# A two-list graph layer: layer norm 2 in six chunks with zero products ahead of TensorE's work, and the second list's tile data in iterations 27 to 33

## The edit

Layer norm 2 runs in six chunks of 4, 8, 10, 10, 8 and 10 blocks; the factors of a chunk are made between the weighting and the statistics of the next. Of the last chunk VectorE makes the normalised blocks. TensorE runs 32 products with zeros after the attention loop, and 16 more after the first four blocks. The second list's counts are made two to an iteration in iterations 1 to 24, and its tile data in iterations 27 to 33.

```diff
-    LATE = 8
+    SECOND = 27
+    NORMS = [(0, 4), (4, 12), (12, 22), (22, 32), (32, 40), (40, NS)]
+    SPIN = 32
...
@@ scalar
-            with act.Fori(1, ITERS - LATE) as i:
+            with act.Fori(1, SECOND - 2) as i:
                 attention(i, False)
-                count_one(i - 1)
+                count_one(i * 2 - 2)
+                count_one(i * 2 - 1)
+            attention(SECOND - 2, False)
+            count_one(NB - 1)
+            attention(SECOND - 1, False)
             keep_partners(0)
-            attention(ITERS - LATE, False)
-            count_one(NB - 3)
-            count_one(NB - 2)
+            attention(SECOND, False)
             keep_partners(1)
...
             root_of1(0)
-            root_of1(1)
             activate1(0)
-            for n, (b0, b1) in enumerate(CHUNKS):
-                if n + 2 < len(CHUNKS):
-                    root_of1(n + 2)
-                if n + 1 < len(CHUNKS):
+            keep_turned4(0)
+            kept_t = 1
+            for n, (b0, b1) in enumerate(NORMS):
+                if n + 1 < len(NORMS):
+                    root_of1(n + 1)
+                if n + 2 < len(NORMS):
                     activate1(n + 1)
@@ tensor
-            with pe.Fori(1, ITERS - LATE) as i:
+            with pe.Fori(1, SECOND) as i:
                 attention(i, False)
...
             turn_list_rows(0)
-            attention(ITERS - 8, False)
+            attention(SECOND, False)
             turn_list_rows(1)
-            attention(ITERS - 7, False)
+            attention(SECOND + 1, False)
             pe.wait_ge(s_partner1, 2)
             pe.wait_ge(s_counts1, NB)
             counts_of(1)
-            attention(ITERS - 6, False)
+            attention(SECOND + 2, False)
...
-            attention(ITERS - 1, False)
+            with pe.Fori(SECOND + 7, ITERS) as i:
+                attention(i, False)
...
+            pe.wait_ge(s_kept, 4)
+
+            def spin(n):
+
+                for _ in range(n):
+                    nc.tensor.matmul(psE[:, :], zero_b[:], hot_b[:, 0, :, :].rearrange("p a n -> p (a n)"),
+                                     start=True, stop=True)
+
+            spin(SPIN)
             pe.wait_ge(s_pT[0], NS)
             pe.wait_ge(s_add[0], NT + 1)
             turn4(0)
-            for t in range(len(TURN4)):
+            products4(0)
+            spin(SPIN // 2)
+            turn4(1)
+            for t in range(1, len(TURN4)):
@@ vector
-            with dve.Fori(NS // 2 + 1, ITERS - LATE) as i:
+            with dve.Fori(NS // 2 + 1, SECOND + 2) as i:
                 attention(i, False)
-            attention(ITERS - 8, False)
-            attention(ITERS - 7, False)
             shared_rows(1)
-            attention(ITERS - 6, False)
+            attention(SECOND + 2, False)
...
-            for n in range(len(CHUNKS) + 1):
-                if n < len(CHUNKS):
-                    residual_and_stats(n)
+            for n in range(len(NORMS)):
+                weighted(n)
                 if n >= 1:
                     scale_and_shift(n - 1)
+                statistics(n)
+            scale_and_shift(len(NORMS) - 1)
+
+            dve.wait_ge(s_scale1, len(NORMS))
+            for b in range(*NORMS[-1]):
+                ins = nc.vector.tensor_scalar(H[:, b, :], X[:, b, :], scale_n[:, b:b + 1], shift_n[:, b:b + 1],
+                                              ALU.mult, ALU.add)
+            v.link(ins)
+            for b0, b1 in LAST_TURNS:
+                nc.vector.tensor_scalar(H[:, b0:b1, :], H[:, b0:b1, :], 0.0, None, ALU.max).then_inc(s_act_last, 1)
```

More of the change, by code:

```diff
@@ L105, in gnn_kernel @@
     assert NS == 5 * PER and PER == 2 * UNIT
+    LAST_TURNS = [(max(b0, NORMS[-1][0]), b1) for b0, b1 in TURN4 if b1 > NORMS[-1][0]]
+    SPIN = 32
     BACK = P * NCOL // LANE
-    assert ROWS % RING == 0 and RING == TPI * GPI and RING - SAME >= TPI and ITERS - LATE < NB == ITERS - LATE + 2
+    assert ROWS % RING == 0 and RING == TPI * GPI and RING - SAME >= TPI
+    assert NB == 2 * (SECOND - 3) + 1 and NS // 2 + 1 < SECOND and SECOND + 7 < ITERS
     ctx = ExitStack()
@@ L289, in gnn_kernel @@
         s_act = [sem("activations0"), sem("activations1")]
+        s_act_last = sem("activations1_last_chunk")
         s_xh = sem("residual0_added")
@@ L713, in _ @@
             list_rows_to_float()
-            with act.Fori(1, ITERS - LATE) as i:
+            with act.Fori(1, SECOND - 2) as i:
                 attention(i, False)
-                count_one(i - 1)
+                count_one(i * 2 - 2)
[3 more added lines that the diff above has]
+            attention(SECOND - 1, False)
             keep_partners(0)
-            attention(ITERS - LATE, False)
-            count_one(NB - 3)
-            count_one(NB - 2)
+            attention(SECOND, False)
             keep_partners(1)
-            attention(ITERS - LATE + 1, False)
-            count_one(NB - 1)
-            with act.Fori(ITERS - LATE + 2, ITERS - 1) as i:
+            with act.Fori(SECOND + 1, ITERS - 1) as i:
                 attention(i, False)
@@ L731, in root_of1 @@
             def root_of1(n):
+                cut = slice(*NORMS[n])
                 act.wait_ge(s_var[1], n + 1)
-                nc.scalar.activation(rstd[:, slice(*CHUNKS[n])], var[:, slice(*CHUNKS[n])], ACT.Sqrt, bias=eps[:, 0:1]
-                                     ).then_inc(s_root[1], 1)
+                nc.scalar.activation(rstd[:, cut], var[:, cut], ACT.Sqrt, bias=eps[:, 0:1]).then_inc(s_root[1], 1)
             def activate1(n):
                 act.wait_ge(s_scale1, n + 1)
-                for b in range(*CHUNKS[n]):
+                for b in range(*NORMS[n]):
                     ins = nc.scalar.activation(H[:, b, :], X[:, b, :], ACT.Relu, scale=scale_n[:, b:b + 1],
@@ L1011, in _ @@
             counts_of(1)
-            attention(ITERS - 6, False)
+            attention(SECOND + 2, False)
             columns_of(1)
-            attention(ITERS - 5, False)
+            attention(SECOND + 3, False)
             pe.wait_ge(s_begun[0], 1)
@@ L1021, in _ @@
             mm.then_inc(s_tile[0], 1)
-            attention(ITERS - 4, False)
+            attention(SECOND + 4, False)
             pe.wait_ge(s_kept, 1)
@@ L1026, in _ @@
             for m in range(2):
-                attention(ITERS - 3 + m, False)
+                attention(SECOND + 5 + m, False)
                 pe.wait_ge(s_kept, 2 + m)
@@ L1030, in _ @@
                                  ).then_inc(s_tile[0], 1)
-            attention(ITERS - 1, False)
+            with pe.Fori(SECOND + 7, ITERS) as i:
+                attention(i, False)
             def turn4(t):
                 b0, b1 = TURN4[t]
-                pe.wait_ge(s_act[1], (b1 - 1) // PER + 1)
+                pe.wait_ge(s_act[1], min(sum(n1 < b1 for _, n1 in NORMS) + 1, len(NORMS) - 1))
+                if b1 > NORMS[-1][0]:
+                    pe.wait_ge(s_act_last, t + 1 - (len(TURN4) - len(LAST_TURNS)))
                 if t >= 2:
@@ L1514, in _ @@
                 residual(i * 2 - 1)
-            with dve.Fori(NS // 2 + 1, ITERS - LATE) as i:
+            with dve.Fori(NS // 2 + 1, SECOND + 2) as i:
                 attention(i, False)
-            attention(ITERS - 8, False)
-            attention(ITERS - 7, False)
             shared_rows(1)
-            attention(ITERS - 6, False)
+            attention(SECOND + 2, False)
             dve.wait_ge(s_xh, NS)
             buckets_begun(1)
-            attention(ITERS - 5, False)
+            attention(SECOND + 3, False)
             tile_data1(0)
-            attention(ITERS - 4, False)
+            attention(SECOND + 4, False)
             tile_data1(1)
             for m in range(2):
-                attention(ITERS - 3 + m, False)
+                attention(SECOND + 5 + m, False)
                 dve.wait_ge(s_tile[0], m + 3)
                 tile_slots(1, m, psE, s_kept)
-            attention(ITERS - 1, False)
+            with dve.Fori(SECOND + 7, ITERS) as i:
+                attention(i, False)
             last = NT // GRP - 1
@@ L1547, in _, with weighted @@
             nc.vector.reciprocal(dinv[:], root[:]).then_inc(s_dinv, 1)
-            def residual_and_stats(n):
-                b0, b1 = CHUNKS[n]
-                cut = slice(b0, b1)
+            def weighted(n):
+                cut = slice(*NORMS[n])
                 v.link(nc.vector.tensor_tensor(
@@ L1554, in residual_and_stats, with statistics @@
                     sums[:, cut, 0:D].rearrange("p b (h d) -> p b h d", h=HEADS),
-                    weights[:, cut, :].rearrange("p b (h a) -> p b h a", a=1).to_broadcast([P, PER, HEADS, DH]),
+                    weights[:, cut, :].rearrange("p b (h a) -> p b h a", a=1).to_broadcast([P, cut.stop - cut.start, HEADS, DH]),
                     ALU.mult))
+            def statistics(n):
+                b0, b1 = NORMS[n]
+                cut = slice(b0, b1)
```

(2 more changed lines are left out.)

## The computation

```python
# 6250 nodes, 96 features, 106250 edges (src, dst)
h = relu(layernorm(x))
q, k, v = h[src] @ qW, h[dst] @ kW, h[dst] @ vW          # 4 heads of 24
e = exp(clip(einsum('ehd,ehd->eh', q, k), -10, 10))
w = e / (segment_sum(e, src)[src] + 1e-8)
x = x + h + segment_sum(w * v, src)
h = relu(layernorm(x))                                    # layer norm 2
g = h @ W_gcn
deg = segment_sum(1, dst) + 1                             # with self loops
agg = segment_sum(g[src] * dinv[src] * dinv[dst], dst)    # dinv = rsqrt(deg)
out = x + mish(agg + b_gcn + h @ W_lin + b_lin)
```

## The kernel as it stood

| what | value |
|---|---|
| median of 3 runs | 2461.27 us (2459.05 to 2461.52) |
| the profiled execution | 2464.2 us, its span 2462.4 us |
| mean granted TensorE clock | 0.61 |
| GpSimd gathers, first list (L486) | 832, 788.8 us busy, 249.5 us "issue" ahead of them |
| GpSimd gathers, second list (L501) | 832, 787.7 us busy, 327.9 us "issue" ahead of them |
| chain that ended last | POOL 54%, issue 21%, DVE 14%, ACT 4%, PE 3% |
| ScalarE count (L692) | 49, 1037 ns each, from 314.8 to 1207.2 us |
| normalised block on ScalarE (L741) | 50, 453 ns each (median), the starts from 1355.8 to 1384.0 us |
| statistics of one block on VectorE (L1559) | 50, 243 ns each (median) |

### Its profile

The page is one execution under the profiler, slowest core; times in us unless marked ns, Lnnn a source line. Parts: engine busy times, 40 slices in busy tenths (PEclk is TensorE's granted clock), DMA queues, the critical chain, the costliest instruction groups (busy, mean ns, idle before and its releaser), DMA issues.

```text
span 2462.4 us, 44510 instructions
## 1 busy us (share of the span) xinstructions
PE 1416.7 (58%) x7701; PEld 1267.3 (51%) x7702; DVE 1603.2 (65%) x6580; ACT 856.8 (35%) x2692; POOL 1597.8 (65%) x1695
## 2 busy tenths in 40 slices
PE   0255687777778878777775545444444444444443
PEld 0133576777677777777664544444444333333332
DVE  9999778888888888788778544444444443344344
ACT  8742355555555555555543400000002200020002
POOL 0000677777777777777773277777777777777774
PEclk9966557766766666666666655555555555555555
DMA  2011322222222222222221111111111111111112
GB/s 58 6 43 46 88 79 79 79 78 78 78 78 78 78 79 79 78 78 78 81 80 37 50 40 39 40 39 39 39 39 40 39 39 39 39 40 39 39 39 65
DMA packets 91727, 140.65 MB, mean 57 GB/s; under 512 B 41200, under 2 KB 64112, under 8 KB 91664
## 3 DMA queue, kind: packets, MB, share of 16 engines
q0 software_dynamic: 67120, 124.14, 18.9%
q1 hardware_dynamic: 23552, 14.73, 2.0%
q10 hardware_dynamic: 992, 1.14, 0.2%
HBM read 128.85 MB, written 11.05 MB: 57 GB/s over the span
## 4 chain that ended last, share of the span: by engine, by line
POOL 54%; issue 21%; DVE 14%; ACT 4%; PE 3%; DMA 2%; ACTq 2%; DVEq 1%; POOLq 0%; SPq 0%
POOL arena L501 31%; POOL arena L486 22%; DVE arena L1186 4%; DVE arena L1187 4%; DVE sums L1424 1%; ACT arena L648 1%; DMA arena<-kv_table,partner 1%; PE psC L981 1%; ACTq L642 1%; PE psB L951 0%; ACT arena L536 0%; DVE low_hot L1447 0%; ACT src_i L692 0%; ACTq L637 0%; ACT H L741 0%
## 5 line engine op out<-in xcount | busy, mean ns | idle before, releaser
L501 POOL DMA_INDIRECT arena<-g_table,pair x832 | 787.7, 947 | 331.6 <-issue 327.9
L486 POOL DMA_INDIRECT arena<-kv_table,partner x832 | 788.8, 948 | 253.4 <-issue 249.5
L1095 PE MATMUL psC<-arena,hot 128*128 x1760 | 440.9, 433 | 577.8 <-SPq L429 550.5
L1095 PEld LDWEIGHTS psC<-arena,hot 128*128 128x128 f32 x1760 | 391.6, 328 | 632.9 <-issue 632.9
L1424 DVE TENSOR_TENSOR sums<-sums,psC 128x100 f32 (+1 forms) x1760 | 443.2, 252 | 410.7 <-PE psC L1095 312.2
L981 PE MATMUL psC<-dst_i,hot 128*128 128x100 f32 x1760 | 358.0, 368 | 126.7 <-DVE dst_i L1495 126.3
L951 PE MATMUL psB<-Q,hotT 128*128 x1768 | 366.7, 376 | 57.9 <-DVE src_i L1459 53.7
L981 PEld LDWEIGHTS psC<-dst_i,hot 128*128 128x128 f32 x1760 | 313.2, 268 | 149.1 <-issue 125.6
L951 PEld LDWEIGHTS psB<-Q,hotT 128*128 128x128 f32 x1768 | 336.5, 283 | 73.9 <-issue 73.1
L648 ACT COPY arena<-arena 128x192 f32 x880 | 244.1, 348 | 150.6 <-SPq L415 65.3
L1408 DVE TENSOR_SCALAR hot<-iota_n,key_l 128x128 f32<-128x128 f32 x880 | 198.5, 299 | 110.6 <-issue 110.6
(11 more groups left out here) (224 smaller groups left out, 1627.3 us busy)
## 6 DMA issues: line engine op xcount, KB each, us to landing
arena<-kv_table,partner POOLq DMA_INDIRECT x832
arena<-g_table,pair POOLq DMA_INDIRECT x832, 2.4
kv_table<-hot SPq DMA_DIRECT2D x10, 480.0 KB, 2.9
g_table<-arena SPq DMA_DIRECT2D x10, 240.0 KB, 2.3
out_x<-arena SPq DMA_DIRECT2D x3, 576.0 KB
list<-pair ACTq DMA_DIRECT2D x1, 832.0 KB, 3.4
rows<-list SPq DMA_DIRECT2D x1, 768.0 KB, 5.4
out_x<-arena SPq DMA_DIRECT2D x1, 528.0 KB
```

Source lines behind the costliest of these rows:

```text
L486: nc.gpsimd.indirect_dma_start(out=kv_ring[:, n % RING, :], out_offset=None, in_=table, in_offset=bass.IndirectOffsetOnAxis(ap=partner[:, ...
L501: nc.gpsimd.indirect_dma_start(out=ring[:, n % RING, :], out_offset=None, in_=table, in_offset=bass.IndirectOffsetOnAxis(ap=pair1[:, n, 1: ...
L1095: mm = nc.tensor.matmul(psC[p][:, j * D:(j + 1) * D], hot[:, g, j, :], row, start=True, stop=True)
```

## Timing with the edit

Run time stayed within half a per cent, down by 0.46%.

| | before | with the change |
|---|---|---|
| median | 2461.27 us (5 runs, 2458.79 to 2466.43) | 2450.17 us (5 runs, 2448.93 to 2454.60) |
| ratio | | 0.9954, 95% interval 0.9944 to 0.9965 |
| span of the profiled execution | 2462.4 us | 2452.5 us |
| norm starts (VectorE's reciprocal of the weights) | 1343.23 us | 1333.48 us |
| from there to the first gather of the second list | 55.4 us | 55.1 us |

The kernel is 11.1 us faster, not 29. The profiled execution is the slowest of its five. Between the two traces the norm starts 9.75 us earlier and takes as long as before. 832 gathers follow in either, and from the first of them to the end it is 1063.8 us before and 1064.0 us after. Over all eight traces of this document that last stretch lies between 1063.8 and 1066.2 us, and the five traces with the changed kernel's attention loop start the norm between 1330.4 and 1334.1 us.

A forecast was written before the change was run, and what follows sets the result against it. GpSimd's gathers bound the kernel except in the attention loop's tail and the norm up to the second list's first gather. Gains there reach the end: 2461.3 - 17 - 12 = 2432 us, range 2422 to 2446.

The forecast's parts named there:

- the first term: Tail of the attention loop: moving the tile data to iterations 27 to 33 starts the norm 17 us earlier.
- the second: From the norm's start to the second list's first gather, 55.4 us before: an estimated 12 us less.
- The debt and where it is paid: Attention loop's last eight iterations: tile data put arithmetic some 14 rows back, 17.5 us, paid after the last gather.
- Arithmetic that could go a little faster than the gathers catches up: Attention loop after iterations 27 to 33: the same debt is won back over the more than 20 iterations remaining.
- The first block comes some 5 us sooner: Start of layer norm 2: the first normalised block is ready some 5 us sooner, part of the 12 us.
- TensorE meets them with less queued, at a higher clock if the zero products keep it: End of the norm: TensorE reaches the last ten blocks with less backlog, perhaps faster clocked; part of the 12 us.
- The scaling of the ten blocks on VectorE: Last chunk of the norm: a cost of about 3 us, set against the norm's gains.
- The 12 us for the norm: Norm's start to the second list's first gather: 12 us less, after sixth-chunk operations (1.5 us) and scaling (3 us).
- The slower side: Iterations 1 to 25: doubled counts slow ScalarE, the ring fills, gathers wait 40 us; 2475 us; slower given 0.04.

## Looking back

### Why the prediction was wrong

It forecast 2432 us (2422 to 2446) by two terms: 17 us because the norm would start earlier, and 12 us because the norm itself would be shorter. The direction was right and the measured 2450.2 us lies outside the range. The kernel gained 11.1 us, and the main cause is the first term at not much over half its size: the attention loop ended 9.75 us earlier (1333.5 in place of 1343.2 us), and with the counts and the tile data moved but the old norm kept, the kernel took 2453.0 us against 2461.5 us. Of the 18 us that are missing, the first term missed 7 us, because the counts made two to an iteration are debt as well, and the second missed nearly all of its 12 us, because TensorE's work at the low clock stayed the tail of the norm.

**The debt and where it is paid.** The prediction said that the tile data in the last iterations are paid for after the last gather. Right: work woven into the last eight iterations puts the arithmetic behind the gathers with no time left to win it back, and the gathers did not stop when it was moved (GpSimd's waits on ring places were 7.9 us in pieces of 0.3 us, against 2.1 us before).

**"Arithmetic that could go a little faster than the gathers catches up".** This step, that over 20 iterations are enough to win the debt back, failed. It priced only the tile data as debt. The 49 counts, two in each of iterations 1 to 24 in place of one, put the arithmetic 16 tiles behind the kernel before by 800 us, the tile data came on top (28 tiles behind the kernel before at 1000 us), and the arithmetic wins back only 0.907 - 0.846 = 0.06 tiles a microsecond. At 1300 us it was still 8 tiles short of the kernel in which 24 of the counts were made ahead of the loop and the rest one to an iteration. That kernel took 2438.2 us against 2461.5 us before, and its attention loop ended at 1322.9 us, 20 us earlier than before and below all five traces with doubled counts (1330.4 to 1334.1 us). So the move of the tile data could bring the 17 us forecast, and more; the doubling of the counts took half of it. The prediction had named the doubled counts (1.04 us each) only as a threat to the gathers, if they cost 1 us an iteration or more. By the tiles they cost 16 / 0.846 = 19 us over 24 iterations, 0.8 us in each; an iteration took 19.75 us with two counts and 19.03 us with one. They never stopped the gathers. The arithmetic won part of it back, and the rest, 10.6 us (1333.5 against 1322.9 us), was paid at the end of the list.

**"The first block comes some 5 us sooner".** It came 8 us sooner after the norm's start (TensorE's first turn at 8.0 us in place of 16.4), and brought little. Blocks 4 to 11 are turned early too, but ScalarE copies them out only behind the ten activations of the third chunk. So the second group of products (blocks 4 to 7) starts 21.0 us after the norm's start; in the old norm the first group started at 22.3 us and the second at 24.9 us. Apart from the first group, TensorE idled or ran zero products until then. The lead of 3.9 us is about what the new norm is worth where both ran at the low clock (below).

**"TensorE meets them with less queued, at a higher clock if the zero products keep it".** This step failed too: "them" are the last ten blocks. The zero products did not keep the clock. It was at 0.50 from 1360 us on, TensorE took 2.5 us for four blocks and worked from 1367.3 to 1382.7 us without a gap, while the last ten blocks were ready on VectorE at 1375.5 us. Without any zero products the ratio to the kernel before was the same 0.9954. With the products by W_gcn in bf16 (four matmuls for four blocks in place of eight in the trace) the kernel was another 6 us faster by the ratios (0.9928 against 0.9954) and the norm 48.0 us long, at the same 0.50 from 1360 us on: TensorE was the tail. The scaling of the ten blocks on VectorE took 3.3 us, as priced.

**The 12 us for the norm.** The forecast took 12 us off the 55.4 us from the norm's start to the first gather of the second list. Measured is 0.3 us between the two traces, 55.4 and 55.1 us. That compares unlike clocks: in the trace before, TensorE ran part of its last groups at the high clock. With the last groups at 0.50, the old norm took 58.0 us and the new 55.1; where the clock came back for the last groups, the old took 55.4 and the new 52.0. The new norm is worth about 3 us in the traces. With the new norm as the only change, the kernel took 2460.3 against 2461.5 us, a ratio of 0.9993 (0.9984 to 1.0003), so even that is not shown by time.

**The slower side.** The prediction's way to a slower kernel was that two counts in an iteration fill the ring and stop the gathers. The counts did cost time, but no wait for a place in the ring was longer than 0.3 us.

### What to carry to other kernels

When side work moves from the end of a stream-bound loop to its middle, add up the debt of all of it, also of the part that is only packed more densely, and divide by the margin of speed over the stream, read from two windows of the trace; here 28 tiles stood against 0.06 tiles a microsecond for 300 us. A first chunk that is ready earlier moves a pipeline only if the engine that copies between the stages is free at that moment: look for the second product, not the first. And idle time before the loop can be the best place for such work: 24 counts put there were worth 12 us by the ratios (0.9906 against 0.9954), 10.6 us of it at the end of the loop.

### What the runs showed of the hardware

TensorE's granted clock did not come out the same for nearly the same work. The norm of the changed kernel ran 15 us without a gap at 0.50; nearly the same stretch in the kernel with the square root moved was at the high clock from 1373.5 us on, 5 us after it began, and those with the new norm alone and with no zero products had it back for the last fourteen blocks, 10 us after their last gap. With the same products the norm was 50 to 55 us long. Zero products at 221 ns each ran at a granted clock of 1.00, but that did not reach far: TensorE then waited 3.75 us for ScalarE, and the turns of the first four blocks took 1.03 us in the changed kernel, as slow as without zero products (1.06 us), and 0.62 us in the kernel with the square root moved, after the same wait. Ten microseconds after the last zero product either was at 0.50.
